# First batch's scatters in the second search, no wait on the key mean's parts, and the gather of 53 rows in two column groups with a zero-one product

## The diff under test

- `SK` holds the three query parts once (48 columns), the maximum's three parts and the index's two: 53, padded with zeros to 64. Tiles of even number write the output's rows 0 to 63, tiles of odd number rows 64 to 127. ScalarE copies the 128 rows to `GQ`, and a product with the zero-one matrix `spread_rows` adds the halves and lays the parts out as the 101 rows of before; ScalarE then copies these to `QS` as before.
- VectorE's seven copies per head for `SK` become two. GpSimd builds `spread_rows` at the start and clears the padding of `SK` in `pads`, and TensorE waits for `pads_ready` ahead of its first gather.
- In the first batch all heads' outputs and indices are kept, in the place of the weights Wq and Wk. GpSimd scatters them during the second search, one transfer per five row maxima; VectorE no longer waits there for a scatter.
- TensorE's wait for `kbarp_ready` before `attend(0)` is gone.

```diff
@@ -93,6 +93,8 @@
     NG = NT // G
     TERMS = 6 * DH
     UP = U + 1
+    HALF_ROWS = 64
+    PARTS = 3 * DH
     CH = (U + P - 1) // P
     PAIRS = H // 2
     ROUNDS = 16
@@ -143,7 +145,12 @@
 
 
         X = sb("x_res", [P, B, NT, D])
-        Wqs, Wks, Wvs, Wos = (sb(n, [P, DC, D]) for n in ("Wq_sb", "Wk_sb", "Wv_sb", "Wo_sb"))
+        Wqk = sb("Wqk_sb", [P, 2, DC, D])
+        Wqs, Wks = Wqk[:, 0], Wqk[:, 1]
+        Wvs, Wos = (sb(n, [P, DC, D]) for n in ("Wv_sb", "Wo_sb"))
+        a = Area(Wqk[:].rearrange("p k c n -> p (k c n)"))
+        ON0 = a.take([H, CH, DH])
+        IDX0 = a.take([H, CH], U32)
         WoG = sb("Wo_gated", [P, DC, D])
         boG = sb("bo_gated", [P, D])
         bqc, bkc = sb("bq_col", [P, DC]), sb("bk_col", [P, DC])
@@ -162,6 +169,7 @@
         iota = sb("iota", [P, UP], FP16)
         qidx = sb("qidx", [P, NT, 2], BF16)
         hcol = sb("hcol", [P, H])
+        spread_rows = sb("spread_rows", [P, TERMS + 6], BF16)
         shiftB = sb("rank_shift", [P, 2], BF16)
         MKs = sb("mask_sums", [P, H], BF16)
         idx_rows = sb("idx_rows", [P, 2], BF16)
@@ -220,7 +228,8 @@
         QS = a.take([2, UP], BF16)
         PX = [a.take([2, UP]) for _ in range(2)]
         a.at = 4 * HALF
-        SK = a.take([2, NT, TERMS + 6], BF16)
+        SK = a.take([2, NT, HALF_ROWS], BF16)
+        GQ = a.take([UP], BF16)
         PX.append(a.take([2, UP]))
         OR = a.take([CH, DH + 1])
         ORr = a.take([CH])
@@ -334,6 +343,7 @@
         k2_used = sem("k2_used")
         sk_ready = sem("sk_ready")
         oh_ready, gathered, idx_ready, idx_used = sem("oh_ready"), sem("gathered"), sem("idx_ready"), sem("idx_used")
+        gq_ready, spread_ready = sem("gathered_copied"), sem("gathered_spread")
         qs_ready, s_ready, p_ready, p_used = sem("qs_ready"), sem("s_ready"), sem("p_ready"), sem("p_used")
         os_ready, oT_ready, oT_used, on_ready = sem("os_ready"), sem("oT_ready"), sem("oT_used"), sem("on_ready")
         pads_ready, key_ones_in, ones_out = sem("pads_ready"), sem("key_ones_in"), sem("ones_out")
@@ -624,6 +634,16 @@
             g.memset(zeros, 0.0).then_inc(zeros_ready, 1)
             g.memset(steps[:], 0).then_inc(pstep, 1)
             pool.wait_ge(pstep, ps.next())
+            g.memset(spread_rows[:], 0.0).then_inc(pstep, 1)
+            pool.wait_ge(pstep, ps.next())
+            for half in range(2):
+                for at, part in enumerate((0, 0, 0, 1, 1, 2)):
+                    cols = spread_rows[:, at * DH:(at + 1) * DH]
+                    g.affine_select(out=cols, in_=cols, compare_op=ALU.not_equal, fill=1.0, base=-(half * HALF_ROWS + part * DH), pattern=[[-1, DH]], channel_multiplier=1)
+                cols = spread_rows[:, TERMS:TERMS + 5]
+                last = g.affine_select(out=cols, in_=cols, compare_op=ALU.not_equal, fill=1.0, base=-(half * HALF_ROWS + PARTS), pattern=[[-1, 5]], channel_multiplier=1)
+                last.then_inc(pstep, 1)
+                pool.wait_ge(pstep, ps.next())
             for q in range(ROUNDS):
                 for k in range(3):
                     last = g.memset(steps[:, q, k:k + 1], (k + 1) << (29 - 2 * q) if q < 15 else (0, 1, 1)[k])
@@ -692,13 +712,14 @@
             def pads(b):
 
                 pool.wait_ge(sp_ready, 2 * b + 2)
+                g.memset(SK[:, :, :, PARTS + 5:].rearrange("p a t c -> p (a t) c"), 0.0)
                 g.memset(OS[:, U:], 1.0).then_inc(pads_ready, 1)
 
             def attend(b):
 
-                def scatter(i, par, n):
-
-                    pool.wait_ge(on_ready, b * H + i * 2 + (n + 1))
+                def scatter(i, par):
+
+                    pool.wait_ge(on_ready, b * H + i * 2 + (par + 1))
                     pool.sem_inc(pool_held, 1)
                     for j in range(CH):
                         w = min(P, U - j * P)
@@ -706,10 +727,20 @@
                             out=heads_out[b], out_offset=bass.IndirectOffsetOnAxis(ap=IDX[0:w, par, j:j + 1], axis=0),
                             in_=ON[0:w, par, j], in_offset=None).then_inc(scattered[par], 16)
 
-                pool.wait_ge(zero_out, 64)
                 with pool.Fori(0, PAIRS) as i:
                     for par in range(2):
-                        scatter(i, par, par)
+                        scatter(i, par)
+
+            def scatter_in_search():
+
+                pool.wait_ge(zero_out, 64)
+                for h in range(H):
+                    for j in range(CH):
+                        w = min(P, U - j * P)
+                        pool.wait_ge(max_done, H * NT + 4 + (h * CH + j + 1) * 5)
+                        g.indirect_dma_start(
+                            out=heads_out[0], out_offset=bass.IndirectOffsetOnAxis(ap=IDX0[0:w, h, j:j + 1], axis=0),
+                            in_=ON0[0:w, h, j], in_offset=None).then_inc(scattered[h % 2], 16)
 
             def experts(b):
 
@@ -754,9 +785,10 @@
             pads(0)
             for u in behind:
                 third_part(1, u)
-            attend(0)
+            pool.wait_ge(on_ready, H)
             for b in reversed(range(B)):
                 output_bias(b)
+            scatter_in_search()
             shifts(1)
             for t in range(NT):
                 value_bias(1, t)
@@ -855,9 +887,14 @@
 
             def attend(b):
 
+                def take_gathered(i, n):
+
+                    act.wait_ge(gathered, b * H + i * 2 + (n + 3))
+                    s.activation(GQ[:, 0:U], PS[:, 4, 0:U], ACT.Identity).then_inc(gq_ready, 1)
+
                 def take_queries(i, par, n):
 
-                    act.wait_ge(gathered, b * H + i * 2 + (n + 3))
+                    act.wait_ge(spread_ready, b * H + i * 2 + (n + 1))
                     s.activation(QS[0:TERMS + 5, par, 0:U], PS[0:TERMS + 5, 4, 0:U], ACT.Identity).then_inc(qs_ready, 1)
 
                 def exps(i, par, gs):
@@ -868,6 +905,7 @@
                         s.activation(PX[k][:, :, 0:U], PS[:, 2 * (k % 2):2 * (k % 2) + 2, 0:U], ACT.Exp, scale=SCALE).then_inc(p_ready, 1)
 
                 s.activation(warm[:], onesF[:, 0:1], ACT.Exp)
+                take_gathered(0, 0)
                 take_queries(0, 0, 0)
 
                 def act_head(i, par, more):
@@ -879,6 +917,8 @@
                         if b == 0 and first and 1 <= k <= 3:
                             second_part(1, NU - 4 + k)
                         if more and k == (5 if first else 3):
+                            take_gathered(i, par + 1)
+                        if more and k == (6 if first else 5):
                             take_queries(i, 1 - par, par + 1)
 
                 for h in range(H):
@@ -1347,7 +1387,7 @@
                 else:
                     add_heads(0, NT - 2)
                 for par in range(2):
-                    v.tensor_copy(SK[:, par, :, TERMS + 3:TERMS + 5], qidx[:])
+                    v.tensor_copy(SK[:, par, :, PARTS + 3:PARTS + 5], qidx[:])
                 dve.wait_ge(prefix_ready, b + 1)
                 v.tensor_tensor(rAB.rearrange("p g n -> p (g n)"), PS[:, 6], MK.rearrange("p g n -> p (g n)"), ALU.mult).then_inc(vstep, 1)
                 dve.wait_ge(vstep, vs.next())
@@ -1359,9 +1399,8 @@
                 h = i * 2 + n
                 hd = i * (2 * DH) + n * DH
                 dve.wait_ge(gathered, b * H + i * 2 + (n + 1))
-                for at, r in enumerate((0, 0, 0, 1, 1, 2)):
-                    v.tensor_copy(SK[:, par, :, at * DH:(at + 1) * DH], QN[:, :, r, bass.ds(hd, DH)])
-                v.tensor_copy(SK[:, par, :, TERMS:TERMS + 3], NM[:, :, bass.ds(h, 1)].rearrange("p t o r -> p t (o r)")).then_inc(sk_ready, 1)
+                v.tensor_copy(SK[:, par, :, 0:PARTS].rearrange("p t (r d) -> p t r d", r=3), QN[:, :, :, bass.ds(hd, DH)])
+                v.tensor_copy(SK[:, par, :, PARTS:PARTS + 3], NM[:, :, bass.ds(h, 1)].rearrange("p t o r -> p t (o r)")).then_inc(sk_ready, 1)
 
 
             def attend(b):
@@ -1382,12 +1421,16 @@
                 def indices(i, par, n):
 
                     dve.wait_ge(idx_ready, b * H + i * 2 + (n + 1))
-                    dve.wait_ge(scattered[par], b * (PAIRS * CH * 16) + (i * (CH * 16) + (n // 2) * CH * 16))
-                    v.tensor_scalar(IDX[:, par], PS[:, 7, CH * P:CH * P + CH], hcol[:, bass.ds(i * 2 + n, 1)], None, ALU.add).then_inc(idx_used, 1)
+                    if b:
+                        dve.wait_ge(scattered[par], b * (PAIRS * CH * 16) + (i * (CH * 16) + (n // 2) * CH * 16))
+                    v.tensor_scalar(IDX[:, par] if b else of_head(IDX0, i, n), PS[:, 7, CH * P:CH * P + CH], hcol[:, bass.ds(i * 2 + n, 1)], None, ALU.add).then_inc(idx_used, 1)
 
                 def take_out(i, par):
                     dve.wait_ge(p_used, b * 32 + i * 4 + (par * 2 + 4))
                     v.tensor_copy(OS[:, 0:U], PS[:, 6 - par, 0:U]).then_inc(os_ready, 1)
+
+                def of_head(kept, i, n):
```

(18 more changed lines are left out.)

## What the kernel has to compute

```python
x = L0_attn_x
h = _layernorm(x) * (1 + ca) + sa
# attention on h
scores = jnp.einsum('bhqd,bhkd->bhqk', q, k) * scale
sparsity = scores.max(axis=-1) - scores.mean(axis=-1)
_, top_idx = jax.lax.top_k(sparsity, U)
q_sel = jnp.take_along_axis(q, top_idx[..., None], axis=2)
attn = jax.nn.softmax(jnp.einsum('bhud,bhkd->bhuk', q_sel, k) * scale, axis=-1)
out_sel = jnp.einsum('bhuk,bhkd->bhud', attn, v)
out = jnp.zeros_like(q).at[bi, hi, top_idx].set(out_sel)
x = x + ga * (out @ Wo + bo)
h = _layernorm(x) * (1 + cb) + sb
x = x + gb * ffn(h)        # soft mixture of experts
```

## The kernel as it stood

| what | value |
|---|---|
| time, median of 3 | 1645.89 us (1643.38 to 1649.92) |
| the profiled execution | 1642.25 us, span 1640.2 us |
| granted TensorE clock, mean of the span | 0.986 |
| TensorE busy | 1489.5 us (91%) |
| VectorE busy | 1218.2 us (74%) |
| ScalarE busy | 1046.4 us (64%) |
| GpSimd busy | 269.7 us (16%) |

### One profiled run, no edit

One profiled execution on the slowest core, in us unless ns is written; L12 is line 12 of the kernel. 1 busy time (PEld: TensorE's weight loads), 2 busy tenths in 40 slices (PEclk: granted clock), 3 DMA queues, 4 the chain that ended last, 5 costly groups with the idle time before them and its releaser, 6 DMA issues.

```text
span 1640.2 us, 28513 instructions
## 1 busy us (share of the span) xinstructions
PE 1489.5 (91%) x8674; PEld 848.3 (52%) x8674; DVE 1218.2 (74%) x2910; ACT 1046.4 (64%) x1404; POOL 269.7 (16%) x317
## 2 busy tenths in 40 slices
PE   7989999998788889999998889979999999989999
PEld 3532222223355532222222655544788986479988
DVE  6689999999866649999999887856756443665511
ACT  4588888887556668888887457763343473333464
POOL 2430000004423362000000213440111000011100
PEclk9999999999989999999999999999999999999999
DMA  5751111131422201121112211220135202014410
GB/s 186 246 154 39 51 46 38 39 97 59 145 66 63 63 22 39 39 51 45 39 39 84 69 36 49 55 66 22 39 124 169 94 32 74 0 34 155 163 48 32
DMA packets 93457, 119.38 MB, mean 73 GB/s; under 512 B 22862, under 2 KB 78766, under 8 KB 92860
## 3 DMA queue, kind: packets, MB, share of 16 engines
q1 hardware_dynamic: 90300, 117.66, 23.4%
q0 software_dynamic: 3072, 0.66, 0.4%
HBM read 93.46 MB, written 24.79 MB: 72 GB/s over the span
## 4 chain that ended last, share of the span: by engine, by line
PE 45%; DVE 33%; issue 13%; ACT 4%; DMA 3%; another core or an unknown queue 1%; POOL 1%; SPq 0%; DVEq 0%; ACTq 0%; PEld 0%; PEldq 0%
DVE work_area L1242 24%; PE psum L2056 7%; PE psum L2120 6%; PE psum L1911 4%; PE psum L1897 4%; PE psum L1999 4%; PE psum L2067 3%; PE psum L1920 3%; PE psum L2076 2%; DVE big_area L1242 2%; PE psum L1726 2%; DMA work_area<-heads_out 2%; PE psum L2110 2%; PE psum L1751 1%; DVE big_area L1375 1%
## 5 line engine op out<-in xcount | busy, mean ns | idle before, releaser
L1242 DVE CUSTOM_DVE_ANT_0 work_area<-psum,work_area 128x1024 f32<-128x1024 f32 x512 | 589.4, 1220 | 10.1 <-PE psum L1787 5.8
L851 ACT ACTIVATE work_area<-psum 128x1024 f32<-128x1024 f32 x512 | 510.8, 1027 | 78.4 <-DVE big_area L1242 29.2
L1787 PE MATMUL psum<-work_area 96*128 96x512 bf16 x1024 | 310.8, 385 | 48.0 <-DVE big_area L1242 7.6
L1777 PE MATMUL psum<-work_area 96*128 96x512 bf16 x1024 | 306.9, 382 | 7.7 <-ACT work_area L851 2.3
L1787 PEld LDWEIGHTS psum<-work_area 96*128 96x128 bf16 x1024 | 64.2, 98 | 266.8 <-DVE big_area L1242 249.5
L1777 PEld LDWEIGHTS psum<-work_area 96*128 96x128 bf16 x1024 | 89.3, 98 | 153.8 <-ACT work_area L851 58.5
L868 ACT ACTIVATE work_area<-psum 128x614 f32<-128x614 f32 x160 | 102.5, 680 | 47.7 <-PE psum L1911 47.6
L705 POOL DMA_INDIRECT heads_out<-work_area x96 | 100.5, 1047 | 189.4 <-DVE work_area L1399 168.2
L2056 PE MATMUL psum<-work_area,xn 128*128 128x128 f32 x1024 | 118.3, 277 | 0.0
L1911 PE MATMUL psum<-work_area 99*128 99x307 bf16 x512 | 94.1, 298 | 26.3 <-ACT expert_out L868 14.0
L2056 PEld LDWEIGHTS psum<-work_area,xn 128*128 128x128 f32 x1024 | 117.0, 193 | 0.2
(11 more groups left out here) (255 smaller groups left out, 2068.1 us busy)
## 6 DMA issues: line engine op xcount, KB each, us to landing
work_area<-in_L_ffn_w_dram SPq DMA_DIRECT2D x32, 1024.0 KB, 5.4
work_area<-k_parts SPq DMA_DIRECT2D x192, 64.2 KB
work_area<-q_parts SPq DMA_DIRECT2D x192, 64.0 KB
k_parts<-work_area SPq DMA_DIRECT2D x24, 384.0 KB, 3.5
q_parts<-work_area SPq DMA_DIRECT2D x16, 384.0 KB, 3.2
big_area<-q_parts SPq DMA_DIRECT2D x16, 384.0 KB, 5.3
work_area<-k_parts SPq DMA_DIRECT2D x32, 192.0 KB
x_res<-in_L_attn_x_dram SPq DMA_DIRECT2D x8, 512.0 KB, 6.7
```

Of the source, the lines that this page charges most:

```text
L851: s.activation(SC[:, t % 4], PS[:, 2 * (n % 2):2 * (n % 2) + 2].rearrange("p a n -> p (a n)"), ACT.Relu).then_inc(relu_done, 1)
L1242: v.tensor_tensor_reduce(SC[:, t % 4], PS[:, 4 + 2 * (t % 2):6 + 2 * (t % 2)].rearrange("p a n -> p (a n)"), SC[:, t % 4], 1.0, -3.0e38, A ...
L1777: last = mm(PS[:, 2 * (n % 2) + k], QS1[par][0:TERMS, t * P:(t + 1) * P], KS[par][0:TERMS, k * 512:(k + 1) * 512], start=True, stop=True)
L1787: last = mm(PS[:, 4 + 2 * (t % 2) + k], QS1[par][0:TERMS, t * P:(t + 1) * P], KS[par][0:TERMS, K1 + k * 512:K1 + (k + 1) * 512], start=Tru ...
```

## On the chip

Change in run time: -1.6%.

The changed kernel takes 1619.74 us (median of 4 executions, 1618.59 to 1624.56) beside 1646.24 us of the kernel before on the same chip: a ratio of 0.9842, 95% interval 0.9821 to 0.9864. It is faster by about 26 us, 1.6%. The profiled execution has a span of 1616.8 us (1640.2 before, 23.4 less).

A forecast was written before the change was run, and what follows sets the result against it. TensorE was taken to set the time of both attentions, VectorE that of the second search. From 1646 us, 10 for the start and 12 for the gather gave 1624 us, 8 in 10 between 1610 and 1636.

The forecast's parts named there:

- The start: Start of first attention: without the wait for the key mean's parts, 7 us idle plus some 3 us of lower-clock products, 10 us.
- The new gather: Each head: gather in two column groups takes 1.1 to 1.5 us, not 2.1; 0.4 us times 30 heads, 12 us.
- half of the freed time would reach the end: Each head: of about 0.8 us freed on TensorE half counts, as exponentials set the pace in mid-head; 0.4 us.
- The scatters: Moved from first attention into VectorE's second search, where GpSimd is empty: nothing counted in either place.
- the chain's unknown waits: First attention: 16.6% of the chain, mostly ordinary pace of the exponentials; removing scatters may end part, nothing counted.
- The strongest way to slower: All 32 heads: both copies delay exponentials 0.43 us each, 28 us, against 10 us at the start: about 1664 us; slower 0.05.

## Looking back

### Why the prediction was right, and where it was wrong

The change made the kernel 1.6% faster, 1619.74 us against 1646.24, and the time forecast, 1624 us, was near. But that it was near is luck: two errors cancelled. The forecast gave 12 us to the new gather and nothing to the move of the scatters, and it is the other way round.

**The main cause.** Two things of about equal weight, both in the first attention, give 21.6 of the 23.4 us that the span lost. The wait on the key mean's parts and the start around it: from the selection's end to the first head's output it takes 26.2 us in place of 37.0, and with the wait put back alone 33.9. And GpSimd's scatters, out of the way: the next 15 heads take 109.7 us in place of 120.5, and with the scatters put back alone 122.1 (the kernel then takes 1629.46 us, 0.9924 of the kernel before on its chip, against 0.9842).

**The start, 10 us forecast, 10.8 us measured: right, in mechanism and size.** The forecast added 7 us of idle time and 3 us for products that ran at the lower clock. TensorE stood idle for 7.65 us for data that the gather does not use. With the old gather put back and the wait still away, the same stretch takes 27.1 us, 9.9 less than before; TensorE's idle time in it falls from 10.7 to 3.1 us, and its 153 products take 24.0 us in place of 26.2, at a granted clock of 0.87 in place of 0.77. So the wait alone is nearly all of it. The rest goes with the new gather: 0.9 us without the wait, 3.1 us with it, so that putting the wait back into the changed kernel costs 7.7 us and not 10.

**The new gather, 0.4 us in each of 30 heads, 12 us: this step failed.** The first half of it was right: 16 tiles in two column groups take 1.3 us where they took 2.1. The product behind them takes 0.34 us, where 0.15 had been forecast, so some 0.5 us of TensorE are freed and not 0.8. (The Trainium skill, "TensorEngine Tiling (Array Packing)", section "When to Use Tiling", has two column tiles for a stationary operand of at most 64 columns; by this trace they give 1.6 times the pace, 8 tiles in 0.65 us in place of 1.06, rather than twice.) What failed is that half of the freed time would reach the end. With the old gather put back into the changed kernel the time is 1618.16 us, the same. In the first attention, once the scatters are gone, a head's first scores wait for its keys, 3.1 us in all with the old gather and 6.8 us with the new: the load of one head's keys, three transfers of 192, 128 and 64 KB, can start only when the head two before has used its buffer. In the chain of the kernel after it stands as

```profile
562.08 7.15 DMA work_area<-k_parts
```

7.15 us from the last issue to landing, about as long as a head is to be. With all scatters left out, leaving out the second copy and the product behind the gather as well did not help (1609.19 us, against 1608.37 with them and without the second batch's scatters); TensorE then waited for the keys up to 2.4 us at a time. Loading 128 of 2048 keys took the heads from 107.6 to 100.7 us. So in this attention time freed on TensorE inside a head runs into the keys; how much the new gather gives with early keys was not run. In the second attention there is more against the gather. The chain there, of the kernel after:

```profile
1010.86 1.13 PE psum L1948
1012.00 0.02 issue
1012.02 0.44 ACT work_area L898
1012.46 0.14 issue
1012.59 0.71 PE psum L1941 x8
```

The product that spreads the parts (L1948) shares its bank of PSUM with the next gather (L1941); that gather waits for ScalarE's second copy, by the trace 4.5 us in 8 waits over these heads, and the late signals described below hold up product and copy. The heads of that attention take 115.4 us with the new gather and 112.0 with the old one put back (114.0 in the kernel before).

**The scatters, nothing forecast, 12.4 us measured in the heads of the first attention: this step failed too.** The forecast read the chain's unknown waits, 16.6%, as mostly the ordinary pace of the exponentials. They were not: in nine of 14 heads of the kernel before the exponential behind the copy of the queries came 1.3 to 1.9 us after that copy, and this delay appears with the transfers and goes with them. It is not the rows written (2 rows per transfer in place of up to 128: 127.0 us), not the landing that VectorE waits for (at most 0.1 us of idle time there in all heads but one), and for the most part not the loads for the second search issued at the same moment (moved away, the heads still took 8.4 us against 7.6 without scatters and 8.7 with both). What is late is not ScalarE but the signal it waits for. In each attention with transfers, in whatever kernel, 6 to 25 of some 125 recorded signals of TensorE's score products rise over 0.5 us, up to 2.2 us, after the last such product has ended by the record; in the nine attentions without transfers none of 128 does. The second attention pays as well: without its scatters its heads take 108.3 us in place of 115.4. How a transfer makes these signals late is not shown: the issuing on GpSimd and the packets of a transfer, about 31 with 2 rows as with up to 128, were never separated, and the profile models the ends of products, so the products themselves might be late. That the scatters cost nothing in the second search was right: it takes 300.8 us with them and 301.2 without.

**The strongest way to slower, both copies delaying the exponentials by 0.43 us each in all heads, 28 us,** did not come. With the old gather put back the 15 heads are 2.1 us shorter in the first and 3.4 us in the second attention, hardly more than equal code differs between executions; so copies and product about use up what the gather gains.

**Not forecast at all:** about 1 us lost ahead of the first selection (388.5 to 389.3 us in the changed kernel and its eight variants, 387.5 before); 1.1 to 2.4 us won in the second search, whose first 9 us had a granted clock of 0.63 before and 1.00 after; and 0.3 to 2.4 us won in the experts. No run shows the cause of any of these.

### What to carry to other kernels

A wait in the chain that the profile cannot name ("an unknown queue", "remote") is not ordinary pace until it is shown to be. Compare the moment the semaphore rises with the recorded end of the work that raises it; if it rises late, look what other engine starts something at that place in every period, and move that away: here GpSimd's indirect transfers cost 12 us in a stage bound by TensorE and ScalarE, and nothing in a stage bound by VectorE, though GpSimd was far from busy in either. And before an engine's share of a loop is cut, look how long the loop's loads take from the freeing of their buffer to landing: here, with two buffers, that time and not the engine set the next limit (about 9 us of some 15 for two heads).

### What the runs showed of the hardware

- While GpSimd's indirect transfers run, signals of TensorE's finished products come late, by up to 2.2 us, and what waits for them with them: ScalarE's exponential behind the copy then came 1.1 to 2.4 us after it. With the scatters put back into the first attention, 55 of the 57 signals of TensorE that were due between the first packet of a head's transfers and the end of GpSimd's last row were over 0.3 us late, and none of the 43 due outside the transfers. It is no less with 2 rows per transfer than with up to 128.
- GpSimd's row of a transfer takes 902 ns with 2 rows and 1025 ns on average with up to 128. (The Trainium skill, "Perfetto Trace Analysis", section "DMA Instruction — SWDGE (GPSIMD)", says that the row of such a transfer ends when its descriptors are generated, not when the data has moved; the trace agrees: with the scatters put back, the last packet of a head's transfers comes 0.8 to 3.0 us after the end of GpSimd's last row.)
- The keys of a head, 384 KB in three transfers, landed 7.15 us after the last issue in the case shown, while the DMA engines are busy for 22% of that attention.
